# Scatter-add into an internal DRAM buffer with spare rows for the padding, and a copy of its first twelve tiles to the output

## The edit

The attention residuals, the early stage's stores and the scatters go to an internal DRAM tensor `acc_dram` of `T + 128` rows instead of the output. The scatter has no bounds check any more, so padding rows are added into the 128 spare rows. These are set to zero at the start: GpSimd clears `xr`, SyncE stores it to the spare rows and waits for that store before it goes on to the loop over the context. At the end, after the reloads of the last four tiles, SyncE issues one DRAM to DRAM copy of the first 12 tiles from `acc_dram` to the output, ahead of the last four stores, and waits for it. The gather keeps its bounds check.

```diff
+    acc_dram = nc.dram_tensor("acc_dram", (T + P, D), F32, kind="Internal").ap()
...
-                sp.dma_start(rows(out, t - 1), x1).then_inc(x1_stored, 16)
+                sp.dma_start(rows(acc_dram, t - 1), x1).then_inc(x1_stored, 16)
...
-                sp.dma_start(x1g[k % MU], rows(out, k)).then_inc(residual_in[k % MU], 16)
+                sp.dma_start(x1g[k % MU], rows(acc_dram, k)).then_inc(residual_in[k % MU], 16)
...
-                sp.dma_start(rows(out, k), y[k % 2]).then_inc(y_stored[k % 2], 16)
+                sp.dma_start(rows(acc_dram, k), y[k % 2]).then_inc(y_stored[k % 2], 16)
...
             for m in range(LATE):
-                sp.dma_start(x1g[m], rows(out, EARLY + m)).then_inc(own_again, 16)
+                sp.dma_start(x1g[m], rows(acc_dram, EARLY + m)).then_inc(own_again, 16)
+            sp.dma_start(out[0:EARLY * P, :], acc_dram[0:EARLY * P, :]).then_inc(out_copied, 16)
             for m in range(LATE):
                 sp.wait_ge(out_ready, m + 1)
                 sp.dma_start(rows(out, EARLY + m), late_y[m]).then_inc(out_stored[m % 2], 16)
+            sp.wait_ge(out_copied, 16)
             for o in range(2):
                 sp.wait_ge(out_stored[o], 16 * LATE // 2)
...
-            nc.gpsimd.indirect_dma_start(out=out, out_offset=bass.IndirectOffsetOnAxis(tile_rows[l][:, 0:1], 0),
-                                         in_=y[l], in_offset=None, compute_op=ALU.add,
-                                         bounds_check=T - 1, oob_is_err=False).then_inc(added, 16)
+            nc.gpsimd.indirect_dma_start(out=acc_dram, out_offset=bass.IndirectOffsetOnAxis(tile_rows[l][:, 0:1], 0),
+                                         in_=y[l], in_offset=None, compute_op=ALU.add).then_inc(added, 16)
...
+            sp.wait_ge(y_zero, 1)
+            sp.dma_start(acc_dram[T:T + P, :], xr).then_inc(spare_zero, 16)
             sp.dma_start(ebias_sb[:], ebias.to_broadcast([P, E])).then_inc(r_bias, 16)
+            sp.wait_ge(spare_zero, 16)
...
         def _(pool):
+            nc.gpsimd.memset(xr, 0.0).then_inc(y_zero, 1)
             nc.gpsimd.memset(ident[:], 0.0).then_inc(constants_ready, 1)
```

More of the change, by code:

```diff
@@ L302, in attention_and_experts @@
         y_ready = sem("y_ready")
+        spare_zero = sem("spare_zero")
+        y_zero = sem("y_zero")
         s_top = sem("r_top")
@@ L320, in attention_and_experts @@
         own_again = sem("own_again")
+        out_copied = sem("out_copied")
         context_in = [sem(f"context_in_{i}") for i in range(4)]
```

## What the kernel has to compute

```python
x = x + attention(layernorm(x), ctx)
hidden = layernorm(x)
scores = sqrt(softplus(flat @ router_w.T))
_, idx = top_k(scores + expert_bias, 4)
topv = take_along_axis(scores, idx, axis=1)
topv = topv / (topv.sum(axis=-1, keepdims=True) + 1e-20)
# for each expert: acc + p[:, None] * (silu(clip(flat @ wg.T)) * clip(flat @ wu.T)) @ wd.T
out = out + swiglu(flat, shared_gate_w, shared_up_w, shared_down_w)
x = x + out
```

## The kernel as it stood

| | |
|---|---|
| time, median of 3 executions | 1514.04 us (1513.92 to 1514.14) |
| the profiled execution's own time | 1514.14 us |
| its span in the profile | 1512.4 us |
| PE busy (TensorE) | 1289.8 us, 85% |
| DVE busy (VectorE) | 1002.8 us, 66% |
| POOL busy (GpSimd) | 889.7 us, 59% |
| ACT busy (ScalarE) | 765.3 us, 51% |
| hardware DMA queue: MB, share of 16 engines | 182.34, 49.3% |
| the chain that ended last: landings of the scatters (DMA out_y<-mem), share of the span | 8% |
| software DMA queue (gathers and scatters): MB, share | 34.64, 12.4% |

### One profiled run, no edit

The page is one execution under the profiler, slowest core; times in us unless marked ns, Lnnn a source line. Parts: engine busy times, 40 slices in busy tenths (PEclk is TensorE's granted clock), DMA queues, the critical chain, the costliest instruction groups (busy, mean ns, idle before and its releaser), DMA issues.

```text
span 1512.4 us, 28650 instructions
## 1 busy us (share of the span) xinstructions
PE 1289.8 (85%) x7858; PEld 651.2 (43%) x7955; DVE 1002.8 (66%) x1895; ACT 765.3 (51%) x943; POOL 889.7 (59%) x882
## 2 busy tenths in 40 slices
PE   7999677888878877888887668989999999999998
PEld 3334334444444444444443334434444444444443
DVE  7555699999999999999999447623333333233333
ACT  2222488888888888888888531112222222122221
POOL 3111289999899999999999602434434444334442
PEclk9999699999999999999999879999999999999999
DMA  9555167776666666666668447175667656565543
GB/s 266 144 145 121 28 126 132 142 140 132 138 143 134 135 135 141 134 141 141 130 136 136 95 173 272 64 236 135 161 181 236 167 148 191 150 184 117 88 64 73
DMA packets 387510, 217.61 MB, mean 144 GB/s; under 512 B 348279, under 2 KB 348407, under 8 KB 383234
## 3 DMA queue, kind: packets, MB, share of 16 engines
q1 hardware_dynamic: 369586, 182.34, 49.3%
q0 software_dynamic: 17872, 34.64, 12.4%
HBM read 104.47 MB, written 37.49 MB: 94 GB/s over the span
## 4 chain that ended last, share of the span: by engine, by line
PE 34%; issue 23%; DVE 16%; DMA 12%; POOL 8%; ACT 3%; DVEq 2%; SPq 2%; POOLq 1%; ACTq 0%; another core or an unknown queue 0%
PE psS L754 16%; DMA out_y<-mem 8%; POOL mem L631 5%; PE psS L762 5%; DVE mem L561 4%; DVE mem L543 4%; PE psS L442 3%; PE psS L1589 2%; DMA mem<-mem 2%; DVEq L1173 1%; PE psP L746 1%; POOL mem L620 1%; ACT mem L504 1%; PE psP L1570 1%; DMA mem<-xn_dram,mem 1%
## 5 line engine op out<-in xcount | busy, mean ns | idle before, releaser
L504 ACT ACTIVATE mem<-mem 128x2048 uint8<-128x2048 f32 x256 | 535.0, 2090 | 71.5 <-POOL mem L620 64.4
L631 POOL TENSOR_SCALAR mem<-mem 128x2048 bf16<-128x2048 uint8 x256 | 485.7, 1898 | 21.3 <-DMA mem<-mem 1.0
L442 PE MATMUL psS<-mem 128*128 128x512 bf16 x929 | 298.2, 396 | 129.5 <-DVE mem L543 61.2
L754 PE MATMUL psS<-mem 128*128 (+1 forms) x752 | 357.2, 618 | 0.1
L561 DVE TENSOR_SCALAR_CACHE_REDUCE mem<-psS,mem 128x1024 f32<-128x1024 f32 x256 | 327.5, 1279 | 0.6 <-PE psS L442 0.6
L543 DVE TENSOR_SCALAR_CACHE_REDUCE mem<-psS 128x1024 f32<-128x1024 f32 x256 | 312.6, 1221 | 17.3 <-PE psS L442 13.8
L788 DVE TENSOR_SCALAR mem<-psS 128x512 f32<-128x512 f32 x94 | 65.1, 693 | 333.7 <-PE psS L754 330.6
L782 ACT ACTIVATE mem<-mem 128x256 f32<-128x256 f32 x94 | 39.3, 418 | 362.3 <-DVE mem L788 362.3
L1151 POOL DMA_INDIRECT out_y<-mem x78 | 124.0, 1590 | 156.6 <-DMA out_y<-mem 119.7
L754 PEld LDWEIGHTS psS<-mem 128*128 128x128 f32 x752 | 139.3, 195 | 152.8 <-issue 148.5
L442 PEld LDWEIGHTS psS<-mem 128*128 128x128 bf16 x1024 | 69.9, 100 | 252.0 <-DVE mem L543 160.4
(11 more groups left out here) (206 smaller groups left out, 1218.7 us busy)
## 6 DMA issues: line engine op xcount, KB each, us to landing
mem<-in_moe_w SPq DMA_DIRECT2D x33, 1536.0 KB, 6.9
xn_dram<-mem SPq DMA_DIRECT2D x33, 256.0 KB, 2.6
mem<-in_x SPq DMA_DIRECT2D x32, 256.0 KB, 3.2
mem<-xn_dram SPq DMA_DIRECT2D x32, 256.0 KB, 2.9
out_y<-mem SPq DMA_DIRECT2D x32, 256.0 KB, 2.3
mem<-mem SPq DMA_TRANSPOSE x288, 3.1
mem<-in_ctx_in SPq DMA_DIRECT2D x16, 256.0 KB, 3.2
mem<-out_y SPq DMA_DIRECT2D x16, 256.0 KB, 4.0
```

The costliest lines, as they stand in the source:

```text
L442: last = nc.tensor.matmul(psS[c][:, k * D:(k + 1) * D], qT[pm][:, hm, :], kT[:, hm, c * HALF + k * D:c * HALF + (k + 1) * D], start=True, ...
L504: nc.scalar.activation(p8[slot], S[slot], ACT.Exp, bias=NB[:, slot:slot + 1], scale=sq[p][:, h:h + 1], accum_out=Z[p][:, h:h + 1]).then_in ...
L631: nc.gpsimd.tensor_scalar(pb[slot], pT[slot].bitcast(U8).rearrange("p (j q b) -> p j b q", b=2, q=P), 1.0, 0.0, ALU.mult, ALU.add).then_in ...
L754: last = nc.tensor.matmul(bankG[o], xT[o if xo is None else xo][:, c, :], w(c * 2 * I, 2 * I), start=(c == 0), stop=(c == DC - 1))
```

## A guess before measuring

Each place had its own limit: VectorE's chain at the start, TensorE in the routed experts, the copy before the last stores in the tail. Terms +1.5 + 0 + 2 = +3.5 us gave 1517.5 us, range 1512 to 1524.

## Timing with the edit

Change in run time: +0.86%.

The changed kernel took 1526.85 us (median; 1524.28 to 1533.77), the kernel before beside it 1513.98 us: 13 us more, a ratio of 1.0086 with a 95% interval of 1.0056 to 1.0116. The profiled execution took 1526.29 us, its span is 1524.2 us.

A forecast was written before the change was run, and what follows sets the result against it.

The forecast's parts named there:

- The routed experts: Routed stage's scatters: TensorE busy 99.7 of 100 us, partly filled tiles landing like full ones; 0, give or take 3 us.
- The start: Second x tile's load waits for the zero store, landing near 25 us; +1.5 us that stays, because VectorE carries the chain.
- The tail: Final copy of 12 tiles at about 250 GB/s takes 12.6 us and delays the last four stores; +2 us.
- The way to be faster: Scatter without check issues and lands 0.3 us sooner in 20 steps, 6 us less: 1509 us; chance of faster 0.1.

## Review

### Why the prediction was wrong

The main cause of the 13 us is that the padding rows of the expert lists are now really written, 3.65 MB more through the software queue. With the bounds check alone put back, the changed kernel came down from 0.86% above the kernel before to 0.37% (1.0086 to 1.0037; the intervals, 1.0056 to 1.0116 and 1.0007 to 1.0067, overlap a little). In six profiles (four of kernels that drop the padding, two of kernels that write it), the twelve lists with 60 real rows or fewer took 5.96 us each on average with padding dropped and 6.97 us with padding written, which is 12 us in all; the other lists together took as long in both. The timings give some 7 us and the profiles 12; how much of the 13 us is the padding is known no better than that.

**The routed experts, put at 0 us, give or take 3: this step failed.** The prediction said itself that partly filled lists would land like full ones, and put that at nothing beside a TensorE that was busy 99.7 of 100 us in one stretch. That stretch was the best one: its neighbours in the kernel before (TensorE's busy time comes second) stood at 97.1 and 94.2.

```profile
1100.00:1200.00 100.00, 97.14 (x283) 45.62 (x282) 32.05 (x77) 20.83 (x48) 42.07 (x32) 1.00 0.71 205
1300.00:1400.00 100.00, 94.17 (x274) 45.12 (x273) 32.13 (x76) 19.36 (x45) 40.68 (x32) 0.97 0.58 155
```

Landings of scatters were already 8% of the chain in the kernel before, and a scatter waits for the one before it, so a late landing has little slack to hide in. In the changed kernel they are 21% of the chain, and the stage from the first to the last scatter took 498.0 us instead of 487.6. The step that failed is thus the overlap: the late landings did not stay hidden behind TensorE. Two things make a padding row cost time; that they do was read from the traces.

The first is what it meets. When an expert's last list is done, its buffer is free and SyncE loads 1.5 MB of weights of a later expert into it, and the last list is the partly filled one. Its scatter and the weight load then often share the DMA engines. In the six profiles, the twelve short lists landed 4.0 us after issue with padding dropped and 4.9 us with padding written when less than 0.1 MB of other transfers moved beside them, and 5.8 against 7.4 us beside 0.3 MB or more. The latest landing of the changed kernel is a list with 27 real rows. The same list in the kernel before (GpSimd in the timeline; the scatter at 1153.99 is the list's):

```profile
1153.99 1.59 POOL L1151 DMA_INDIRECT out_y<-mem  x1 [0.30 <-issue]
1158.63 1.04 POOL L1129 DMA_INDIRECT mem<-xn_dram,mem  x1 [3.06 <-DVE mem L1262]
1159.98 1.59 POOL L1151 DMA_INDIRECT out_y<-mem  x1 [0.30 <-issue]
```

and in the changed kernel, followed by the DMA issues of 1158 to 1169.9 us with their us to landing:

```profile
1158.02 1.59 POOL L1157 DMA_INDIRECT acc_dram<-mem  x1 [6.49 <-DMA acc_dram<-mem]
1159.92 1.04 POOL L1135 DMA_INDIRECT mem<-xn_dram,mem  x1 [0.31 <-issue]
1169.94 1.59 POOL L1157 DMA_INDIRECT acc_dram<-mem  x1 [8.98 <-DVE mem L1267]
...
mem<-in_moe_w SPq DMA_DIRECT2D x1, 1536.0 KB, 9.9
acc_dram<-mem POOLq DMA_INDIRECT x1, 11.1
```

The next scatter follows after 5.99 us in the one and after 11.92 us in the other; the 27 rows landed after 4.70 us, the 128 rows after 11.1 us. Row count alone does not make this difference. In the kernel before, the rows moved from 1157.2 to 1158.1 us, just as one weight load ended, with none of its packets or the next one's beside them; in the changed kernel, they moved from 1160.2 to 1168.3 us with 1.6 MB of two weight loads beside them. So it is an extreme case, and luck of timing is in it. Nor do only short lists meet a load: 8 of the 11 landings above 7 us in the changed kernel are of full lists, and 6 of the 7 before. With the weight loads cut to almost nothing, no scatter took longer than 5.6 us. The Trainium skill, page "DMA: Bandwidth & Descriptors", section "Issuing engines are not separate DMA queues", says that transfers started by different engines run on the same 16 DMA engines and interleave; the landings of 128 rows here, 4.9 us alone and up to 11.1 us beside weight loads, agree with it.

The second is VectorE's register load, by which it reads each list's expert. With the weight loads cut, the changed kernel still took 4.0 us longer in the routed stage than the kernel before with the same cut (505.1 against 501.1 us, one execution of each), and the difference arose at lists with few real rows: for one of 27 rows the register load took 407 ns with padding dropped and 975 ns with padding written, and the step to the next scatter 5.93 and 6.49 us.

**The start, put at +1.5 us that stay.** The size was near: the second x tile landed at 24.86 us, forecast near 25, and its statistics began 1.8 us later than before (24.88 against 23.07 us). Whether it stays is not settled. With the zero store and its wait added alone the ratio was 1.0015, some 2 us, with an interval (0.9988 to 1.0041) that holds 1. In the changed kernel's profile the last softmax pass of attention began 2.8 us late, yet the first scatter went out at 1004.1 us, against 1004.3.

**The tail, put at +2 us.** The sum was near, the copy was not. It was forecast at 12.6 us of moving (250 GB/s) and 2 us to land, so at 14.6 us from its issue; it landed after 12.4 us, and its packets moved from 1511.0 to 1520.8 us, 9.7 us or some 320 GB/s. The span ended 4.2 us instead of 2.5 us after VectorE's last instruction, so 1.7 us: the last store went out at 1520.1 us, 1.1 us before the copy had landed, and took 3.6 us to land instead of 2.0. With the copy left out the span ended 2.6 us after VectorE again, and the last store landed after 2.0 us.

**The way to be faster, a scatter without its check issues and lands sooner.** (Its 6 us less would have been 1508 us, not the 1509 that it names.) It doesn't: 1591 ns against 1590 ns to issue, and a full list with no weight load beside it landed after 4.87 us before and after (medians). Nor does the other DRAM tensor matter: with the internal buffer alone the ratio was 1.0003 (0.9975 to 1.0031).

The terms by the timed runs and the tail are then 7 us for the padding, where 0 was forecast, about 2 us for the start (not sure) and 1.7 us for the copy, some 11 of the 13 us; the rest lies within the intervals.

### What to carry to other kernels

Dropping padding in an indirect DMA can be worth more than it seems: here the rows that aren't written are missing from the DMA engines often just when weights are loaded, because the partly filled list is the last of its group and its end frees the buffer. Before an effect on a chained transfer is called hidden, look at more than the one fullest stretch of the busiest engine, and at the share that its landings already have in the chain. Replacing a check by spare rows saved no instruction time here and brought 3.65 MB of traffic, a zero store and a copy.

### What the runs showed of the hardware that was not expected

With the weight loads cut, a register load of VectorE from on-chip memory took 0.30 us when no scatter row was moving and 0.9 us on average, at most 1.03 us, while a scatter's rows moved, with no other transfer of size beside it. Scatter rows are not the only thing beside which it is slow: with full weight loads, the twelve loads of the kernel before that fell beside a gather's packets and a weight load, and no scatter row, took 0.54 us on average and up to 0.94 us. TensorE's own loads of the same value had a median of 0.30 us in both. The Trainium skill, page "DMA: Bandwidth & Descriptors", section "Latency and other measured facts", puts a floor of about 600 ns under `tensor_load`; the traces here don't agree: half of that was the shortest, and for this kernel the measured 0.30 us stands.

Cutting the weight loads made the kernel longer: in one execution its span was 1523.4 us instead of 1512.4 us, and its time, 1525.15 us, is above all 19 of the uncut kernel timed beside it. VectorE's register loads in the kernel before, without and with the cut (ns min/median/max, whole span):

```profile
L1173 DVEq TENSOR_LOAD <-mem x78: 301/314/1106, 995.2 to 1478.0; - x78
```

```profile
L1173 DVEq TENSOR_LOAD <-mem x78: 300/894/1029, 992.7 to 1487.6; - x78
```

With full weight loads, scatters now and then land late, and from then on the register load falls before the scatter's packets and takes 0.31 us; steps are then 5.6 to 5.8 us. Without them nothing shifts the scatters, the register load falls among their packets for 66 of 76 lists, and most steps take 6.5 to 6.6 us. That the register load alone makes this difference was read from the traces and not tried in a run of its own.

A row that the bounds check dropped still went out as a packet, of 8 bytes instead of 2,048: the software queue had 17,872 packets with and without the check.
